# An eight-core attention and expert layer: four x buffers, spread key products, query heads as 8 KB rows, stages that run into one another

### What does this kernel compute?

```python
x = x + attn(layernorm(x))   # x: 4 x 2048 x 2048, f32
x = x + ffn(layernorm(x))
# attn: q = x Wq.T + bq (32 heads of 64), k and v (8 heads of 64, each for 4 query heads),
#       rotary positions on q and k, causal softmax(q k / 8) v, then Wo and bo
# ffn:  shared = (silu(x Ws_gate) * (x Ws_up)) Ws_down                 # hidden 2816
#       routed = sum over the 2 best of 8 experts by softmax(x W_g):
#                score * (silu(x Wg[e]) * (x Wu[e])) Wd[e]             # hidden 1408
#       ffn = routed + shared
```

### What was edited?

- Four x buffers, in the place where the keys' matrix is later put; so the constant key rows are loaded behind the last tile. The constants have three signals, and each engine waits for its own. The ones beside the values are set by GpSimd; its weight loads begin when the first tile is in, and the first two query weights no longer wait for the last tile.
- Key products: one bank (16 products) behind each tile from the fourth.
- The rotated queries are stored as [head, half, 32, 4 x 1024], so that a head is loaded as 64 rows of 8 KB; they were 256 pieces of 2 KB.
- Three barriers are gone; single waits stand in their place. The last head goes through its steps from the longest to the shortest.
- The router's weights are loaded in attention, behind the output weights. The last six of the down weights' casts are issued without waiting for earlier ones. The shared expert's first weights are issued when the output product is done. The experts' offsets are read into registers during the shared expert.

```diff
-    q_d = dram_own("q_rot", [HKV, 2, 128, NQ], BF16)
+    q_d = dram_own("q_rot", [HKV, 2, 32, 4 * NQ], BF16)
-    xst = [at((128 + 8 * r) * KB, E, F32) for r in range(2)]
+    xst = [at(8 * r * KB, E, F32) for r in range(4)]
 def q_rot_out(n):
-        return [q_d.ap()[h, ab, :, cc * 512:(cc + 1) * 512] for ab in range(2)]
+        return [bass.AP(q_d, (h * 2 + ab) * 128 * NQ + cc * 512, [[NQ, 4], [4 * NQ, 32], [1, 512]]) for ab in range(2)]
 def load_query_head(h):
-            SP.dma_start(out=q_aug[h % 2][32 * ab:32 * (ab + 1), :].rearrange("p (g t) -> p g t", t=NQ),
-                         in_=bass.AP(q_d, (h * 2 + ab) * 128 * NQ, [[NQ, 32], [32 * NQ, 4], [1, NQ]])
-                         ).then_inc(qh_in[h % 2].sem, 16)
+            SP.dma_start(out=q_aug[h % 2][32 * ab:32 * (ab + 1), :], in_=q_d.ap()[h, ab]).then_inc(qh_in[h % 2].sem, 16)
 def front_sync():
...
-        for t in range(2, 16):
-            SP.wait_ge(ln_out.sem, t - 1)
-            SP.dma_start(out=xst[t % 2], in_=dx[t * 128:(t + 1) * 128, :]).then_inc(x_in[t % 2].sem, 16)
-            if t == 3:
-                for h in range(HKV):
-                    SP.dma_start(out=k_aug[64:128, h * T:(h + 1) * T], in_=dkaug).then_inc(ka_in.sem, 16)
+        for t in range(4, 16):
+            SP.wait_ge(ln_out.sem, t - 3)
+            SP.dma_start(out=xst[t % 4], in_=dx[t * 128:(t + 1) * 128, :]).then_inc(x_in[t % 4].sem, 16)
...
         SP.wait_ge(ln_out.sem, 16)
+        for h in range(HKV):
+            SP.dma_start(out=k_aug[64:128, h * T:(h + 1) * T], in_=dkaug).then_inc(ka_in.sem, 16)
 def front_gpsimd():
+        POOL.wait_ge(x_in[0].sem, 16)
         for r in range(4):
             POOL.dma_start(out=wv[:, r * 4 * KVD:(r + 1) * 4 * KVD], in_=dWv[r]).then_inc(wv_in[r].sem, 16)
-        POOL.wait_ge(t_turn.sem, 2)
+        POOL.memset(v_one, 1.0).then_inc(v_init.sem, 1)
         for r in range(4):
             POOL.dma_start(out=wk[r], in_=dWk[r]).then_inc(wk_in[r].sem, 16)
+        for h in range(2):
+            POOL.dma_start(out=wq[h], in_=dWq[h]).then_inc(wq_in[h].sem, 16)
+    def add_keys(g):
+        c, j, ab = g // 4, g // 2 % 2, g % 2
+        n = 2 * c + j
+        if n >= 2 and ab == 0:
+            PE.wait_ge(r_rd.sem, n - 1)
...
+        for f in range(FT):
+            m = PE.matmul(PS(4 + 2 * j + ab), wk[2 * j + ab][:, f * 128:(f + 1) * 128],
+                          xT3[:, f, c * 512:(c + 1) * 512], start=f == 0, stop=f == FT - 1)
 def front_tensor():
-        PE.wait_ge(con_in.sem, 64)
+        PE.wait_ge(id_in.sem, 16)
...
-                if u % 4 == 3:      # all four key banks of 512 tokens
+                if u >= 3:
+                    add_keys(u - 3)
+        for g in range(13, 16):
+            add_keys(g)
 def front_vector():
-        DVE.memset(v_one, 1.0).then_inc(v_init.sem, 1)
-        DVE.wait_ge(v_init.sem, 1)
 def front_scalar():
-        ACT.wait_ge(con_in.sem, 64)
+        ACT.wait_ge(eps_in.sem, 16)
...
-    stage_end()                     # behind the front, attention and the output product
-    steps = [(h, p) for h in range(HKV) for p in range(NP)]
+    steps = [(h, p if h < HKV - 1 else NP - 1 - p) for h in range(HKV) for p in range(NP)]
 def attention_gpsimd():
+        POOL.wait_ge(r_mm.sem, NKR + NQR)
...
+        POOL.wait_ge(v_cp.sem, 16)
+        POOL.dma_start(out=wr..., in_=...hWr...).then_inc(wr_in.sem, 16)
         for k in range(4 * NEXP):
-            if k >= 2:
+            if 2 <= k < 4 * NEXP - FREE_RUN:        # FREE_RUN = 6
                 POOL.wait_ge(dn_cast[k % 2].sem, 16 * (k // 2))
 def wo_sync():
-        SP.dma_start(out=bo_rows, in_=dbo).then_inc(bo_in.sem, 16)
+        SP.wait_ge(o_mm.sem, NPAIR)
         for t in range(8):
+            if t == 1:
+                SP.wait_ge(o_out.sem, len(steps))
+                SP.dma_start(out=bo_rows, in_=dbo).then_inc(bo_in.sem, 16)
 def shared_gpsimd():
-        for r in range(2):
-            POOL.wait_ge(xa_st[r].sem, 16 * 4)
+        POOL.wait_ge(wo_mm.sem, 16)
         for u in range(4):
             POOL.dma_start(out=gus[u], in_=dGUs[u]).then_inc(gu_in[u].sem, 16)
```

More of the change, by code:

```diff
@@ L159, in build_program @@
     ctop = C.p
-    con_in = Sig(nc, "consts_loaded")
+    con_in = Sig(nc, "biases_loaded")
+    id_in = Sig(nc, "masks_loaded")
+    eps_in = Sig(nc, "float_consts_loaded")
     k_aug = at(0, HKV * T, BF16)
@@ L188, in build_program @@
     bv3 = bv_rows.rearrange("p (h c) -> p h c", c=64)
-    x_in = [Sig(nc, "x_tile_loaded_%d" % r) for r in range(2)]
+    x_in = [Sig(nc, "x_tile_loaded_%d" % r) for r in range(4)]
     ln_stat = Sig(nc, "norm_factors_made")
@@ L231, in load_query_head, with load_key_tables @@
         for ab in range(2):
-            SP.dma_start(out=q_aug[h % 2][32 * ab:32 * (ab + 1), :].rearrange("p (g t) -> p g t", t=NQ),
-                         in_=bass.AP(q_d, (h * 2 + ab) * 128 * NQ, [[NQ, 32], [32 * NQ, 4], [1, NQ]])
-                         ).then_inc(qh_in[h % 2].sem, 16)
+            SP.dma_start(out=q_aug[h % 2][32 * ab:32 * (ab + 1), :], in_=q_d.ap()[h, ab]).then_inc(qh_in[h % 2].sem, 16)
+    def load_key_tables(c):
+        for r, d in enumerate((dkcos, dksin)):
+            SP.dma_start(out=ktab[r], in_=d[c]).then_inc(kt_in.sem, 16)
@@ L236, in front_sync @@
     def front_sync():
         SP.dma_start(out=xst[0], in_=dx[0:128, :]).then_inc(x_in[0].sem, 16)
-        SP.dma_start(out=conb, in_=dconb).then_inc(con_in.sem, 16)
-        SP.dma_start(out=xst[1], in_=dx[128:256, :]).then_inc(x_in[1].sem, 16)
-        SP.dma_start(out=conf, in_=dconf).then_inc(con_in.sem, 16)
-        SP.dma_start(out=bias, in_=dbias).then_inc(con_in.sem, 16)
-        SP.dma_start(out=bv_rows, in_=dbv).then_inc(con_in.sem, 16)
-        for r, d in enumerate((dkcos, dksin)):
-            SP.dma_start(out=ktab[r], in_=d[0]).then_inc(kt_in.sem, 16)
@@ L245, in front_sync @@
-        for t in range(2, 16):
-            SP.wait_ge(ln_out.sem, t - 1)
-            SP.dma_start(out=xst[t % 2], in_=dx[t * 128:(t + 1) * 128, :]).then_inc(x_in[t % 2].sem, 16)
-            if t == 3:
-                for h in range(HKV):
-                    SP.dma_start(out=k_aug[64:128, h * T:(h + 1) * T], in_=dkaug).then_inc(ka_in.sem, 16)
[L251 to L256, removed]
+        SP.dma_start(out=conf, in_=dconf).then_inc(eps_in.sem, 16)
@@ new lines, in front_sync @@
+        SP.dma_start(out=conb, in_=dconb).then_inc(id_in.sem, 16)
+        for t in range(1, 4):
+            SP.dma_start(out=xst[t], in_=dx[t * 128:(t + 1) * 128, :]).then_inc(x_in[t].sem, 16)
+        SP.dma_start(out=bv_rows, in_=dbv).then_inc(con_in.sem, 16)
+        SP.dma_start(out=bias, in_=dbias).then_inc(con_in.sem, 16)
+        load_key_tables(0)
+        for t in range(4, 16):
+            SP.wait_ge(ln_out.sem, t - 3)
+            SP.dma_start(out=xst[t % 4], in_=dx[t * 128:(t + 1) * 128, :]).then_inc(x_in[t % 4].sem, 16)
+            if t >= 9 and t % 2 == 1:
+                n = (t - 9) // 2
+                store_rotated(n)
+                if n % 2 == 1:
+                    load_key_tables(n // 2 + 1)
@@ L260, in front_sync @@
             SP.dma_start(out=qtab[r], in_=d).then_inc(qt_in.sem, 16)
+        store_rotated(4)
+        store_rotated(5)
+        load_key_tables(3)
         SP.wait_ge(v_mm.sem, 16)
@@ L302, in front_gpsimd @@
             POOL.tensor_tensor(out=rot[n % 2][1], in0=rt[2], in1=rt[3], op=OP.add).then_inc(r_out.sem, 1)
+    def add_keys(g):
[3 more added lines that the diff above has]
+            PE.wait_ge(r_rd.sem, n - 1)
+        if c == 0:
+            PE.wait_ge(wk_in[2 * j + ab].sem, 16)
+        for f in range(FT):
+            m = PE.matmul(PS(4 + 2 * j + ab), wk[2 * j + ab][:, f * 128:(f + 1) * 128],
+                          xT3[:, f, c * 512:(c + 1) * 512], start=f == 0, stop=f == FT - 1)
+        if ab == 1:
+            m.then_inc(r_mm.sem, 1)
     def front_tensor():
-        PE.wait_ge(con_in.sem, 64)
+        PE.wait_ge(id_in.sem, 16)
         for t in range(17):
@@ L330, in front_tensor @@
                 m.then_inc(v_mm.sem, 1)
-                if u % 4 == 3:
[L332 to L344, removed]
+                if u >= 3:
+                    add_keys(u - 3)
+        for g in range(13, 16):
+            add_keys(g)
         xo = xT.rearrange("p (f t o c) -> p f t o c", t=8, o=2, c=128)
@@ L384, in stats @@
         def stats(t):
-            DVE.wait_ge(x_in[t % 2].sem, 16 * (t // 2 + 1))
+            DVE.wait_ge(x_in[t % 4].sem, 16 * (t // 4 + 1))
             if t >= 2:
                 DVE.wait_ge(ln_out.sem, t - 1)
-            norm_factors(xst[t % 2], t % 2).then_inc(ln_stat.sem, 1)
+            norm_factors(xst[t % 4], t % 2).then_inc(ln_stat.sem, 1)
         stats(0)
-        DVE.memset(v_one, 1.0).then_inc(v_init.sem, 1)
-        DVE.wait_ge(v_init.sem, 1)
         for t in range(17):
@@ L402, in front_vector @@
                 if u == 0:
-                    DVE.wait_ge(con_in.sem, 64)
```

(55 more changed lines are left out.)

### What does the profiler show before the change?

The page is one execution under the profiler, slowest core; times in us unless marked ns, Lnnn a source line. Parts: engine busy times, 40 slices in busy tenths (PEclk is TensorE's granted clock), DMA queues, the critical chain, the costliest instruction groups (busy, mean ns, idle before and its releaser), DMA issues.

```text
span 2656.5 us, 39341 instructions; the slowest of 8 cores (2625.9 to 2656.5 us)
## 1 busy us (share of the span) xinstructions
PE 2100.2 (79%) x12110; PEld 1126.0 (42%) x12253; DVE 859.8 (32%) x1587; ACT 653.4 (25%) x894; POOL 288.6 (11%) x355
## 2 busy tenths in 40 slices
PE   2678978866866687969999889599989998896771
PEld 1333433322322233534444444377767766542330
DVE  4443368866866672430010111011111111001102
ACT  2330027755755571210000111000000000121110
POOL 0012320000000002211000000000100000013212
PEclk9899979988988898989999899799999999998986
DMA  8327569999999704458446488899999999979896
GB/s 196 122 86 150 111 116 169 132 114 115 115 113 112 102 1 112 143 122 179 76 71 109 133 192 205 148 174 173 173 177 172 173 172 190 311 278 293 289 286 205
DMA packets 94622, 419.13 MB, mean 158 GB/s; under 512 B 13676, under 2 KB 19820, under 8 KB 67436
## 3 DMA queue, kind: packets, MB, share of 16 engines
q0 software_dynamic: 38256, 265.34, 57.4%
q1 hardware_dynamic: 42936, 127.14, 17.5%
q10 hardware_dynamic: 13248, 24.12, 2.4%
HBM read 539.08 MB, written 129.70 MB: 252 GB/s over the span
## 4 chain that ended last, share of the span: by engine, by line
PE 51%; DMA 25%; DVE 7%; issue 6%; another core or an unknown queue 4%; ACT 3%; DVEq 2%; POOL 2%; ACTq 0%; SPq 0%; POOLq 0%; PEldq 0%; PEld 0%
PE psum L1159 15%; DMA arena<-gu_experts 11%; PE psum L1004 10%; PE psum L1018 5%; DMA arena<-rows,arena 5%; PE psum L770 4%; DVE arena L610 4%; PE psum L548 4%; PE psum L353 3%; PE psum L517 3%; PE psum L341 2%; DMA arena<-down_rounded 2%; PE psum L567 2%; ACT arena L649 2%
## 5 line engine op out<-in xcount | busy, mean ns | idle before, releaser
L1159 PE MATMUL psum<-arena 128*128 x5039 | 759.1, 299 | 133.9 <-DMA arena<-down_rounded 61.3
L1159 PEld LDWEIGHTS psum<-arena 128*128 128x128 bf16 x5060 | 497.1, 98 | 380.8 <-issue 175.4
L610 DVE TENSOR_REDUCE arena<-psum 128x1 f32<-128x512 f32 (+1 forms) x576 | 384.2, 690 | 136.4 <-PE psum L521 110.9
L517 PE MATMUL psum<-arena 128*128 128x512 bf16 (+1 forms) x619 | 222.2, 370 | 161.6 <-DMA arena<-q_rot 97.3
L649 ACT ACTIVATE arena<-psum 128x1024 bf16<-128x1024 f32 x288 | 290.2, 1023 | 211.6 <-PE psum L548 209.4
L1004 PE MATMUL psum<-arena 128*128 128x512 bf16 x1379 | 305.9, 382 | 16.2 <-DMA arena<-gu_shared 14.5
L1244 DVE TENSOR_TENSOR arena<-psum,arena 128x256 bf16<-128x256 f32 x132 | 54.5, 413 | 543.2 <-ACT arena L1279 543.2
L1004 PEld LDWEIGHTS psum<-arena 128*128 128x128 bf16 x1408 | 138.4, 98 | 182.8 <-issue 19.5
L1279 ACT ACTIVATE arena<-psum 128x256 bf16<-128x256 f32 x132 | 49.5, 375 | 609.5 <-PE psum L1159 609.5
L548 PE MATMUL psum<-arena 128*128 128x512 bf16 x576 | 185.6, 386 | 16.1 <-ACT arena L649 9.6
L517 PEld LDWEIGHTS psum<-arena 128*128 128x128 bf16 x640 | 63.3, 99 | 312.8 <-issue 285.7
(11 more groups left out here) (116 smaller groups left out, 1544.3 us busy)
## 6 DMA issues: line engine op xcount, KB each, us to landing
arena<-gu_experts POOLq DMA_DIRECT2D x88, 1024.0 KB, 28.6
down_rounded<-dn_experts POOLq DMA_DIRECT2D x32, 1408.0 KB, 26.9
arena<-down_rounded POOLq DMA_DIRECT2D x32, 1408.0 KB, 20.9
arena<-x_tm SPq DMA_DIRECT2D x24, 1024.0 KB, 6.7
rows<-arena ACTq DMA_DIRECT2D x92, 256.0 KB, 7.5
arena<-gu_shared POOLq DMA_DIRECT2D x22, 1024.0 KB, 8.5
x_slots<-zero_rows SPq DMA_DIRECT2D x23, 512.0 KB, 44.6
arena<-x_slots SPq DMA_DIRECT2D x23, 512.0 KB, 4.9
```

The source lines that it names most:

```text
L517: m = PE.matmul(PS(b % 2, k * w, (k + 1) * w), q, k_aug[:, h * T + k0: h * T + k0 + w], start=True, stop=not diag)
L610: DVE.tensor_reduce(out=pm3[:, g0:g0 + ng, k0 // 512], axis=AX.X, op=OP.max, in_=PS(b % 2, 0, ng * w).rearrange("p (g c) -> p g c", c=w)). ...
L1159: return PE.add_instruction(mybir.InstMatmult(start_tensor_calc=start, stop_tensor_calc=stop, tile_size=(128, 128), tile_position=(0, 0), ...
```

### What were the times without the change?

| | before |
|---|---|
| time, median of 3 runs (lowest to highest) | 2677.32 us (2651.09 to 2793.64) |
| the profiled execution: its time, its span | 2658.52 us, 2656.5 us |
| spans of the eight cores | 2625.9 to 2656.5 us |
| PE busy | 2100.2 us, 79% |
| DVE, ACT, POOL busy | 859.8, 653.4, 288.6 us |
| front, first attention product at | 361.7 us |
| first product of the output stage at | 1017.7 us |
| first product of the shared expert at | 1162.4 us |
| last product of the shared expert ends at | 1681.5 us |

### What was predicted before the run?

Until the routed part, arriving transfers and TensorE were taken to bound the kernel in turn. Gains of 45 + 90 + 28 - 10 = 153 us off a 2656 us span gave 2510 us, likely between 2465 and 2580.

### What happened to the run time?

Change in run time: -5.7%.

| | before | after |
|---|---|---|
| time, median | 2664.78 us (2651.09 to 2793.64, 4 runs) | 2510.59 us (2499.7 to 2517.57, 4 runs) |
| the profiled execution: span of its slowest core | 2656.5 us | 2510.0 us |
| median span of the eight cores | 2645.3 us | 2492.1 us |
| PE busy | 2100.2 us, 79% | 2129.0 us, 85% |

The ratio of the new time to the old is 0.9434, with a 95% interval from 0.9356 to 0.9512. In a second series the same kernel took 2498.34 us beside 2654.36, ratio 0.9388 (0.9327 to 0.945).

A forecast was written before the change was run, and what follows sets the result against it.

The forecast's parts named there:

- A load costs by its pieces, and 40 us are free before TensorE needs it: Attention: a head load's 60 us is a price per 2 KB piece; a quarter of the pieces takes 15 to 25 us.
- the tile of x that it was taken from: Front: a 1 MB tile in 8 KB rows, waited for only 24 us in traffic taken as comparable.
- 90 us out of attention: Attention: five query-head loads hold TensorE 97 us in all; about 90 us gained.
- 45 us out of the front: Front: most waits for the last constant (23 us) and tile loads (24 and 8 us) go; about 45 us gained.
- 28 us out of the joins: Joins between stages: waits for router and shared weights and at the front's end go; about 28 us gained.
- 13, 11 and 6: Joins: us for the router weights, the shared weights and the end of the front, in that order.
- Ten of them given back: After attention: first residual tiles and output bias meet the casts' tail; 10 us taken off the gain.
- The routed part stays as it is: Routed part, the last stage: no change in time.
- The other side that was named: Attention: head load waits for bytes, casts hold back residual tiles; only some 30 us gained, about 2630 us; no separate chance.

### Why the prediction came out right, and which of its steps did not

The forecast was 2510 us; 2510.6 was measured, and 2498.3 in a second series. **The main cause of the gain is the layout of the query heads: 64 rows of 8 KB instead of 256 pieces of 2 KB for each head load.** Put alone into the kernel before, it took the time from 2661.3 to 2579.2 us (ratio 0.9675, interval 0.9602 to 0.9748); taken out of the kernel after, it left 2586.8 us (ratio 0.9723), and five waits of about 20 us for the query loads were back, 96.4 us in all. That is about half of the gain. Luck had a part in how near the sum came: the forecast was 45 + 90 + 28 - 10 = 153 us, and the stages gave 38 in the front, 85 in attention (102 by the layout, 17 lost again) and 28 in the joins, some 150 in all. The layout gave more than was taken for it, and a loss that nobody forecast stood in place of one that hardly came.

- **A load costs by its pieces, and 40 us are free before TensorE needs it.** Right in kind. Beside the casts of the down weights 256 pieces took 55 to 61 us, and 512 pieces of half the size, the same bytes, took 102 to 112. The load in 64 rows of 8 KB held up nothing. It took 27 to 30 us by the times of its semaphore in the trace, a little more than the 15 to 25 forecast: a piece of 8 KB costs about twice one of 2 KB. The reading behind the forecast was weak, as the tile of x that it was taken from moved when the core's DMA engines carried 236 GB/s, twice what they carried beside the casts. The packets show the mechanism: while 256 pieces moved, the casts moved 233 to 249 of their rows of 22,528 bytes, and while 512 pieces moved 439 to 494, so that each piece waits for about one row of 3.1 us; with the casts all but over, 512 pieces moved in 7.3 us. The Trainium skill, page "DMA: Bandwidth & Descriptors", section "Queues, rings and completion order", says that each DMA engine goes round among the queues that have work and takes a packet from each in turn, typically of 9 to 17 descriptors. A descriptor is the order to move one piece; the trace has 256 pieces of 2,048 bytes for one load. The turns agree with this trace. The size of a turn doesn't: here it was about one piece against one row, and the measurement decides.
- **90 us out of attention.** 85 on the median core (642.2 to 557.6), but as the sum of two things. With the layout alone attention became 102 us shorter: the 97 us of waits and 5 more. Without the barrier in front of it, it became 17 longer again.
- **45 us out of the front.** Tiles and keys fell from 229.4 to 183.1 us, and to 176.7 in the second profile; the queries grew from 116.0 to 123.9 and 123.3. Net that is 38 and 45 us, so the term had its size. The longer queries were not in the forecast. They follow the layout: 121 to 124 us in every kernel with 8 KB rows, 116 to 118 in those with 1 or 2 KB pieces. Storing into it is slower (the fastest pair of stores landed 4.2 us after its second one was issued, with 2 KB pieces 1.8), and GpSimd then waits for the store of two turns ago (31.8 us in five waits on core 0, between 180 and 355 us, and 23.9 in the second profile; 8.9 with 2 KB pieces). Which of the front's changes gave the 46 us no run separates.
- **28 us out of the joins.** Right in length: 9.4 + 15.6 + 22.9 us became 3.9 + 3.1 + 12.7, 28.2 us less. The numbers that it was added up from, 13, 11 and 6, make 30.
- **Ten of them given back where the first residual tiles and the output bias meet the tail of the casts.** This is the step that failed, in place and in size. The output product stayed at 120 us on the median core; only on the slowest one did it take 124.5, with the output bias landing after 13 us instead of 6 to 8. The price came at the other end, and was 17 us: in attention's first steps TensorE waits 13 to 16 us, since ScalarE may not write its first shift before the last query stores are in memory. With the barriers back attention took 540.0 us, without them 557.6. Those stores take 26 to 29 us, because they go out together with sixteen output weight loads and are written in the slower form: with 2 KB pieces and the same order of work they took 6 to 8 us, with the weight loads held back until the stores had landed 4 to 5, and in neither did TensorE wait for them. What the forecast feared shows in full only in that last kernel: attention ended 17 us earlier, the casts did not, the output bias took 21 to 28 us, the output product 138 us instead of 120, and the time was unchanged (2498.9 beside 2498.3 us).
- **The routed part stays as it is.** So it did: 968.2, 963.3 and 960.5 us. The register loads moved out of its start took away an idle time of 18.4 us ahead of its first products, and most of it went into the waits for the expert weights that follow (9.4 us before, 25.7 after, up to 1760 us). The 5 to 8 us less are no gain of theirs: with only the layout changed, and the idle time still there, the routed part took 958.3 us.
- **The other side that was named,** casts pushed out of attention holding back the output stage, is a real limit that the change just touches. The casts run at a DMA share near 1 from the start of attention to about 860 us, and TensorE now ends attention at that same time. With the 8 KB rows alone in the kernel before, the chain of waits ran from cast to cast, and 12 us of the 102 came back as a longer way into the output stage. With the barriers back, the one behind attention opened only when the last cast had landed (868 us on core 0, where attention had ended at 852).

The second term to mend was the worth of a removed barrier: with the barriers put back into the kernel after, the three joins took 31 us more, but two runs took 2513 and 2516 us, beside 2487 to 2518 for the kernel after. Attention was 17.6 us shorter with them, so that by these stages some 13 us of the 31 are left; the times don't settle it.

The Trainium skill, page "DMA: Bandwidth & Descriptors", section "Why a DMA increments its semaphore by 16 and not by 1", says that a transfer issued from SP runs on the largest number of DMA engines, up to 16, that divides the slowest dimension of both its access patterns. For the store, whose memory side begins with a dimension of 4, that is 4 engines; before it was 128 rows on both sides, so 16. The traces agree. A store's semaphore changes five times in the new layout, once 0.9 us after the issue and four times as it lands, and sixteen times in the old one. The last pair of stores is 256 pieces of 1 KB in both layouts, beside weight rows of 4 KB that took about 0.4 us each. By one row for each piece that makes 64 turns or 26 us on 4 engines and 16 turns or 6 us on 16, an estimate; 26 to 29 and 6 to 8 us were measured, and in that time the weights moved about 1,000 rows and 240 rows, which is 63 and 15 for each of the 16 engines.

### What carries over to other kernels?

A small load that must land in time beside a stream of long rows is priced by its pieces, each of which waited here for about one row of the stream: count the pieces, and give the array in memory the layout that the reader wants in long rows. Look at what the writer pays for that layout, and at who waits for its last store. Before taking a barrier away or pulling a transfer forward, find what is then first: here it was the stream of casts, as long as attention, and once attention ended before it, what was won at one end was handed back at the other.

### What did the runs show of the hardware?

- Beside two casts in flight, a load of 512 KB took 27 to 30 us in pieces of 8 KB, 55 to 61 in 2 KB and 102 to 112 in 1 KB. The last two are 0.20 to 0.24 us a piece, and 5 to 9 GB/s of the 110 to 120 that moved. While 256 pieces moved, the casts moved 233 to 249 rows of 22,528 bytes; with the casts all but over, 512 pieces of 1 KB moved in 7.3 us.
- A store of 128 rows of 1 KB whose side in memory began with a dimension of 4 raised its semaphore in five steps instead of sixteen, and a pair of them landed after 26 to 29 us beside weight loads, instead of 6 to 8.
- In one execution the granted clock of the front differed by core. Cores 2, 3, 6 and 7 had 0.81 for 161 us, from 63 us on, which lies between the two levels of 1.2 GHz (0.5) and 2.4 GHz (1.00). The others had 1.00. In the 40 us before, from 20 to 60 us, TensorE had been busy for 23.3 us on core 2 and 24.1 on core 0. From 60 to 190 us the mean was 0.82 on core 2 and 1.00 on core 0, in the same program, and tiles and keys took 190.8 and 176.7 us: 14 us. In the second profile core 2 had 1.00 as well. The windows of core 0 and of core 2 in the first profile, then of core 2 in the second:

```profile
60.00:190.00 130.00, 122.11 (x694) 60.00 (x693) 68.41 (x120) 40.84 (x52) 22.45 (x18) 1.00 0.57 150
```

```profile
60.00:190.00 130.00, 128.80 (x617) 60.10 (x627) 62.96 (x112) 41.23 (x52) 17.45 (x14) 0.82 0.51 140
```

```profile
60.00:190.00 130.00, 121.44 (x682) 59.97 (x692) 68.43 (x120) 41.09 (x52) 22.14 (x18) 1.00 0.55 149
```

The slowest core of the first profile was one of the four (core 6, 190.9 us for tiles and keys, beside 176.7 on the slowest of the second). Whoever compares only the slowest cores of two profiles puts such 14 us down to a change.
